# Last layer's operand made inside the attention pipeline, and a step change with later adjacency products and earlier keys

## The edit

The phase `operand3` is gone. The pipeline has two more rounds for step two: one round after a tile's x3, `norm_at` normalizes it (three ScalarE activations, five small GpSimd operations), and one round later `last_at` transposes it, multiplies it with Wg3 (loaded into the space of `ua`) and evicts the product. `Ha` shares its space with the operand `V` of the adjacency products, so the products of the first 22 tiles go to a buffer in DRAM and come back in one transfer at round `tiles + LATE`; the last four are written into `Ha` directly. Step two's adjacency products begin LATE = 5 rounds later than the tile number says (one before). At the step change the first 22 key tiles are read back at round NT, the other four are copied straight from PSUM, and queries and keys are made ahead of the other dense product of the tile.

```diff
--- before.py
+++ after.py
@@ -46,6 +46,7 @@
 BLK = (0, 4, 7, 10)
 AGG = (0, 7, 14, 20, 26)
 LAG = 4
+LATE = 5
 POINT, GAP, GOAL, MASS, BELOW = 0, 2, 3, 4, 5
 
 
@@ -116,6 +117,7 @@
         xo_d = nc.dram_tensor("xo_d", [NT, P, 2 * D], F32).ap()
         q0_d = nc.dram_tensor("q0_d", [NT, P, P], F32).ap()
         kq_d = nc.dram_tensor("kq_d", [NT, P, 2 * P], F32).ap()
+        h3_d = nc.dram_tensor("h3_d", [NT, P, D], F32).ap()
         tiled = lambda d: d.rearrange("(t p) c -> t p c", p=P)
         xin_t, x1_t, x2_t, x3_t = (tiled(d) for d in (xin, x1_d, x2_d, x3_d))
 
@@ -484,6 +486,8 @@
             U = ab("U", [P, NPAD])
             PT = [ab(f"PT{k}", [P, 2, max(WIDE[k::2]) * P]) for k in range(2)]
             junk_y = ab("junk_y", [P, D], mybir.dt.uint8)
+            junk_x = ab("junk_x", [P, D], mybir.dt.uint8)
+            stat3 = ab("stat3", [P, 2, 8])
             nmax = ab("nmax", [P, 2])
             Zs = ab("Zs", [P, 2])
             rz = ab("rz", [P, 4])
@@ -521,6 +525,8 @@
             zin = [xt, xn]
             y, x2b = xo[:, :, 0:D], xo[:, :, D:2 * D]
             x3b = kq[:, :, 0:D]
+            w3 = ua[:, :, 0:D]
+            hT3, h3o, cn3 = ub[:, :, 0:D], ub[:, :, D:2 * D], uc[:, :, 0:D]
             halves = lambda ap: ap.rearrange("p (h c) -> p h c", h=2)
 
             tiles = 2 * NT
@@ -530,11 +536,16 @@
             search_at = lambda i: shown(i - 2)
             turn_at = lambda i: shown(i - 3)
             post_at = lambda i: shown(i - 4)
-            agg_at = lambda i: i if 0 <= i < NT else i - 1 if NT <= i - 1 < tiles else None
-            sent_at = lambda i: agg_at(i - 1)
-            rounds = NT + LAG + NT + 4
             first = lambda n: n is not None and n < NT
             second = lambda n: n is not None and n >= NT
+            agg_at = lambda i: i if 0 <= i < NT else i - LATE if NT <= i - LATE < tiles else None
+            sent_at = lambda i: agg_at(i - 1)
+            norm_at = lambda i: post_at(i - 1) - NT if second(post_at(i - 1)) else None
+            last_at = lambda i: post_at(i - 2) - NT if second(post_at(i - 2)) else None
+            rounds = NT + LAG + NT + 6
+            early = NT - LAG
+            spread = [b for i in range(rounds + 1) for b in [last_at(i)] if b is not None and i <= tiles + LATE]
+            kept = len(spread)
             turned = lambda i: sum(first(sent_at(k)) or first(post_at(k)) for k in range(i))
             dense_g = lambda i: sum(first(sent_at(k)) for k in range(i))
             dense_x = lambda i: sum(first(post_at(k)) for k in range(i))
@@ -560,6 +571,10 @@
                 t_ready, z_step, zg_done, y1_done = s("t_ready"), s("z_step"), s("zg_done"), s("y1_done")
                 y_ready, c_ready, x_step, x3_done = s("y_ready"), s("c_ready"), s("x_step"), s("x3_done")
                 ln_a, ln_p = s("ln_act"), s("ln_pool")
+                ln3_a, ln3_p, normed3 = s("ln3_act"), s("ln3_pool"), s("normed3")
+                tp3_done, hT3_ready, d3_done, h3_copied = s("tp3_done"), s("hT3_ready"), s("d3_done"), s("h3_copied")
+                w3_in, h3_in = s("w3_in"), s("h3_in")
+                h3_out = [s("h3_out0"), s("h3_out1")]
                 max_ready, exp_done, probs_ready = s("max_ready"), s("exp_done"), s("probs_ready")
                 search, rnd, fixed_done, consts = s("search_step"), s("round_step"), s("fixed_done"), s("consts")
                 init, bracketed = s("bracket_step"), s("bracketed")
@@ -617,18 +632,35 @@
                                 sp.dma_start(xo_d[X], xo[:, X % 2]).then_inc(xo_out[X % 2], 16)
                                 sp.wait_ge(kq_copied, X + 1)
                                 sp.dma_start(kq_d[X], kq[:, X % 2]).then_inc(kq_out[X % 2], 16)
+                            if i == NT:
+                                for q in range(2):
+                                    sp.wait_ge(kq_out[q], 16 * (early // 2))
+                                sp.wait_ge(lg_done, SLOTS * NT)
+                                sp.dma_start(K2[:, 0:early * P].rearrange("p (t i) -> p t i", i=P),
+                                             kq_d[0:early, :, 0:P].rearrange("t p i -> p t i")).then_inc(ops_in, 16)
+                                load_q(NT)
+                                load_q(NT + 1)
                             if X == NT - 1:
                                 for q in range(2):
-                                    sp.wait_ge(kq_out[q], 16 * (NT // 2))
                                     sp.wait_ge(xo_out[q], 16 * (NT // 2))
-                                sp.dma_start(K2[:].rearrange("p (t i) -> p t i", i=P),
-                                             kq_d[:, :, 0:P].rearrange("t p i -> p t i")).then_inc(ops_in, 16)
-                                load_q(NT)
-                                load_q(NT + 1)
                                 sp.dma_start(Hc[:], xo_d[:, :, D:2 * D].rearrange("t p c -> p t c")).then_inc(hc_in, 16)
+                            if i == NT + LAG:
+                                sp.wait_ge(uc_done, NT)
+                                sp.wait_ge(ub_done, NT)
+                                sp.dma_start(w3, Wg3.rearrange("(c p) f -> p c f", p=P)).then_inc(w3_in, 16)
                             if second(X):
                                 sp.wait_ge(x3_done, X - NT + 1)
                                 sp.dma_start(x3_t[X - NT], x3b[:, X % 2]).then_inc(x3_out[X % 2], 16)
+                            W = last_at(i)
+                            if W is not None and W < kept:
+                                sp.wait_ge(h3_copied, W + 1)
+                                sp.dma_start(h3_d[W], h3o[:, W % 2]).then_inc(h3_out[W % 2], 16)
+                            if i == tiles + LATE:
+                                for q in range(2):
+                                    sp.wait_ge(h3_out[q], 16 * sum(b % 2 == q for b in spread))
+                                sp.wait_ge(agg_copied, tiles)
+                                sp.dma_start(Ha[:, 0:kept], h3_d[0:kept].rearrange("t p c -> p t c")).then_inc(h3_in, 16)
+                        sp.wait_ge(h3_in, 16)
                         for q in range(2):
                             sp.wait_ge(x3_out[q], 16 * (NT // 2))
 
@@ -667,6 +699,7 @@
                                 pe.wait_ge(q_in[t % 2], 16 * (t // 2 + 1))
                                 if t == NT:
                                     pe.wait_ge(ops_in, 16)
+                                    pe.wait_ge(kq_copied, NT)
                             if SLOTS * t + k >= 1:
                                 pe.wait_ge(lg_copied, SLOTS * t + k)
                             w = WIDE[k] * P
@@ -735,10 +768,29 @@
                                     if dense_g(i + 1):
                                         pe.wait_ge(zt_copied, dense_g(i + 1))
                                         pe.wait_ge(v_copied, dense_g(i + 1))
+                                    xaT3 = gx[:, D:2 * D].rearrange("p (c i) -> p c i", c=DC)
+                                    product(misc[:, 0:P], [wkk[:, c] for c in range(DC)], xaT3, P)
+                                    product(misc[:, P:2 * P], [wqq[:, c] for c in range(DC)], xaT3, P).then_inc(qk_done, 1)
                                     product(dense, xaT, uc, 2 * D).then_inc(uc_done, 1)
-                                    product(misc[:, 0:P], [wkk[:, c] for c in range(DC)], gx[:, D:2 * D].rearrange("p (c i) -> p c i", c=DC), P)
-                                    product(misc[:, P:2 * P], [wqq[:, c] for c in range(DC)], gx[:, D:2 * D].rearrange("p (c i) -> p c i", c=DC),
-                                            P).then_inc(qk_done, 1)
+                                W = last_at(i)
+                                if k == 1 and W is not None:
+                                    pe.wait_ge(normed3, W + 1)
+                                    if W >= 1:
+                                        pe.wait_ge(hT3_ready, W)
+                                    else:
+                                        pe.wait_ge(kq_copied, NT)
+                                    for c in range(DC):
+                                        last = nc.tensor.transpose(misc[:, c * P:(c + 1) * P], cn3[:, W % 2, c * P:(c + 1) * P], ident[:])
+                                    last.then_inc(tp3_done, 1)
+                                if k == 2 and W is not None:
+                                    pe.wait_ge(hT3_ready, W + 1)
+                                    if W >= 1:
+                                        pe.wait_ge(h3_copied, W)
+                                    else:
+                                        pe.wait_ge(w3_in, 16)
+                                        pe.wait_ge(xo_copied, NT)
+                                    hT = hT3[:, W % 2]
+                                    product(dense, [hT[:, c * P:(c + 1) * P] for c in range(DC)], w3, D).then_inc(d3_done, 1)
                                 if n is not None:
```

(56 more changed lines are left out.)

## What the kernel has to compute

```python
def _layernorm(x, axis=-1, eps=1e-05):
    m = jnp.mean(x, axis=axis, keepdims=True)
    v = jnp.var(x, axis=axis, keepdims=True)
    return (x - m) / jnp.sqrt(v + eps)
...
    def _adj_from_feats(Xa, W1, W2, W3):
        Q = Xa @ W1
        K = Xa @ W3
        logits = Q @ W2 @ K.T / TAU
        idx = jnp.argsort(-logits, axis=1)
        vals = jnp.take_along_axis(logits, idx, axis=1)
        csum = jnp.cumsum(jax.nn.softmax(vals, axis=1), axis=1)
        k_i = jnp.sum(csum < P_NUC, axis=1) + 1      # P_NUC = 0.9
        ...
        return jax.nn.softmax(masked, axis=1)
...
    # _L2_gnn_ref, STEPS = 2; Rf, Rb are S + I scaled by its row and column sums
    Xf, Xb, Xa = (X, X, X)
    Z = jnp.zeros_like(X)
    for s in range(STEPS):
        A = _adj_from_feats(Xa, W1, W2, W3)
        Xf = Rf @ Xf
        Xb = Rb @ Xb
        Xa = A @ Xa
        Z = Z + (Xf @ U1[s] + Xb @ U2[s] + Xa @ U3[s])
    Y = X + Z
    ...
    return (Y - mu) / jnp.sqrt(var + LN_EPS) * gamma + beta

    # _L3_gnn_ref
    support = x @ weight
    return (1.0 - ts) * support + ts * (adj @ support)

h = jnp.maximum(_layernorm(x, axis=-1), 0.0)
x = x + _L0_gnn_ref(h, adj, L0_gnn_W, L0_gnn_b)
h = jnp.maximum(_layernorm(x, axis=-1), 0.0)
x = x + _L1_gnn_ref(h, adj, L1_gnn_weight)
h = jnp.maximum(_layernorm(x, axis=-1), 0.0)
x = x + _L2_gnn_ref(h, adj, ...)
h = jnp.maximum(_layernorm(x, axis=-1), 0.0)
x = x + _L3_gnn_ref(h, adj, L3_gnn_t, L3_gnn_weight)
```

## Where the time went without the edit

| | us |
|---|---|
| median of 3 runs | 3963.76 (3961.23 to 3964.24) |
| profiled execution, its own time | 3962.56 |
| its span in the trace | 3960.8 |
| TensorE busy | 3227.6 (81%) |
| VectorE busy | 2525.5 (64%) |
| ScalarE busy | 1895.9 (48%) |
| GpSimd busy | 912.6 (23%) |
| search pass on VectorE, L1025, 208 times | 767.0, 3687 ns each |
| adjacency products of step two, L688, 1352 times | 616.1, 607 ns each |
| VectorE waiting for GpSimd's brackets, 2100 to 3512 us (waits) | 2.3 |
| first product of layer three starts (chain of waits) | 3660.32 |

### One profiled run, no edit

The page is one execution under the profiler, slowest core; times in us unless marked ns, Lnnn a source line. Parts: engine busy times, 40 slices in busy tenths (PEclk is TensorE's granted clock), DMA queues, the critical chain, the costliest instruction groups (busy, mean ns, idle before and its releaser), DMA issues. The chain is left out here.

```text
span 3960.8 us, 41430 instructions
## 1 busy us (share of the span) xinstructions
PE 3227.6 (81%) x13212; PEld 2327.1 (59%) x13212; DVE 2525.5 (64%) x3692; ACT 1895.9 (48%) x2318; POOL 912.6 (23%) x2268
## 2 busy tenths in 40 slices
PE   3399989996999999999886878776887784446999
PEld 2288878884677677767532444443444443334888
DVE  5533310004989999999508999999999999941000
ACT  2211111115788787878325655554665565514000
POOL 1222211111122121212102323232333232322111
PEclk9999999997999999999998989888998897765999
DMA  8644434432122221212141111111111110001444
GB/s 289 225 160 153 158 124 160 164 127 77 52 62 60 62 61 58 64 56 60 43 123 43 51 48 52 36 48 35 52 49 48 48 34 9 8 17 64 160 170 150
DMA packets 129558, 342.24 MB, mean 86 GB/s; under 512 B 14272, under 2 KB 85376, under 8 KB 116096
## 3 DMA queue, kind: packets, MB, share of 16 engines
q1 hardware_dynamic: 129408, 340.40, 26.3%
HBM read 307.97 MB, written 32.37 MB: 86 GB/s over the span
## 5 line engine op out<-in xcount | busy, mean ns | idle before, releaser
L1025 DVE SCALAR_TENSOR_TENSOR U<-E,trial 128x3327 f32<-128x3327 f32 x208 | 767.0, 3687 | 0.0
L649 PE MATMUL bank<-Hc,PT 128*128 128x256 f32 x2704 | 643.0, 390 | 46.5 <-ACT PT L788 46.5
L649 PEld LDWEIGHTS bank<-Hc,PT 128*128 128x128 f32 x2704 | 527.2, 196 | 173.4 <-ACT PT L788 60.6
L688 PE MATMUL bank<-big,adj 128*128 128x512 f32 x1352 | 616.1, 607 | 0.0
L662 PE MATMUL tr<-ident,E 128*128 128x128 f32 x1352 | 206.5, 297 | 437.8 <-DVE E L1074 437.8
L788 ACT ACTIVATE PT<-tr 128x1024 f32<-128x1024 f32 x208 | 178.5, 858 | 690.6 <-PE tr L662 689.7
L321 PE MATMUL bank<-big,adj 128*128 128x256 f32 x2028 | 451.3, 383 | 39.2 <-DMA adj<-adjT 39.2
L756 ACT ACTIVATE junk<-E,neg_c 128x3327 uint8<-128x3327 f32 x156 | 479.1, 3071 | 5.1
L756 ACT ACTIVATE junk<-E,neg_3c 128x3327 uint8<-128x3327 f32 x156 | 477.9, 3063 | 0.0
L688 PEld LDWEIGHTS bank<-big,adj 128*128 128x128 f32 x1352 | 252.9, 193 | 344.6 <-issue 344.5
L662 PEld LDWEIGHTS tr<-ident,E 128*128 128x128 f32 x1352 | 177.4, 154 | 469.1 <-DVE E L1074 451.2
(11 more groups left out here) (178 smaller groups left out, 3674.4 us busy)
## 6 DMA issues: line engine op xcount, KB each, us to landing
adj<-adjT SPq DMA_DIRECT2D x39, 1664.0 KB, 6.9
E<-adjT SPq DMA_DIRECT2D x39, 1664.0 KB, 6.8
adj<-adjT SPq DMA_DIRECT2D x104, 448.0 KB, 3.4
adj<-adjT SPq DMA_DIRECT2D x104, 384.0 KB, 3.4
adj<-adjR SPq DMA_DIRECT2D x13, 1664.0 KB, 8.0
E<-adjR SPq DMA_DIRECT2D x13, 1664.0 KB, 8.5
xt<-x_d SPq DMA_DIRECT2D x78, 128.0 KB, 6.5
xt<-xin SPq DMA_DIRECT2D x52, 128.0 KB, 6.8
```

The source lines that it names most:

```text
L649: last = mm(axp[:, 0:D], PT[k % 2][:, h, i * P:(i + 1) * P], Hc[:, j], start=(k == 0 and h == 0 and i == 0), stop=(k == SLOTS - 1 and h == ...
L688: last = mm(agg[:, 0:w], adj[:, j], rhs[:, j], start=(j == 0), stop=False)
L1025: V_.scalar_tensor_tensor(out=U[:, 0:N], in0=e, scalar=point, in1=e, op0=ALU.is_ge, op1=ALU.mult, accum_out=found))
```

## Forecast, written ahead of the run

The prediction took VectorE to pace the attention steps, with nothing to do at the two seams where the change acts. Sum: 3963.8 - 75 - 100 + 4 = 3793 us, range 3774 to 3820.

## Measured

Run time went down by 3.4%.

The changed kernel takes 3827.92 us (median of 4, 3826.86 to 3830.42), and the kernel before 3962.52 (now the median of 4 runs): a ratio of 0.9661, 95% interval 0.9644 to 0.9678. That is 134.6 us less, where 171 were forecast; 3827.9 lies 8 us above the stated range. The span of the profiled execution is 3825.5 us.

The account below looks back on a forecast made before the run.

Parts of the forecast that it names:

- The step change: Between steps one and two: step two's first row maximum at about 1982 us instead of 2057.2, 75 us saved.
- The operand phase: Between step two's last normalization and layer three: layer three's first product near 3560 us instead of 3660, 100 us saved.
- The price inside step two: Step two's added ScalarE activations, small products and tiny GpSimd operations per tile: 4 us added for collisions.
- The strongest way to the other side: Step two: in-order ScalarE and GpSimd waits make brackets 7 us or more late in 26 rounds; about 3975 us; slower 0.03.

## Looking back

### Why the prediction missed, and where it was right

**The step change, forecast -75 us, was right.** (Step two's adjacency products begin four rounds later than before; the forecast says five.) The forecast read the length of the drained pipeline off the end of step two, where the same transposes and value products stand without adjacency products beside them. The first row maximum of step two came at 1981.0 us instead of 2057.2 (1982 was forecast), and the stretch from step one's last probabilities to step two's first trial fell from 150.2 to 70.5 us. Most of it is TensorE's list: with the adjacency products begun one round late as before, but the rest of the change kept, the gap ahead of that maximum was 96.8 us instead of 35.7, and the kernel took 3886.4 instead of 3827.9 us. The early keys, on which the forecast also put weight, were worth 16.2 us together with the new order of queries and keys.

**The operand phase, forecast -100 us, was right.** From the last probabilities of step two to layer three's first product it is 46.5 us instead of 146.5. Layer three itself takes 300.5 us in both kernels. With the step change alone and the separate phase kept, the kernel took 3888.1 us; so moving the operand into the pipeline brought 60 us net, 100 won at the end and 39 lost in the searches (1423.7 to 1462.7 us).

**The price inside step two, forecast +4 us, was the wrong step: it was +43.3.** The searches of step two, which VectorE paces, grew from 1419.5 to 1462.7 us. The main cause of the miss is the place of the new normalization block in GpSimd's list: with the same five operations moved behind the sum for y, and nothing else changed, the searches took 1424.6 us and the kernel 3791.5 us, which is 36.5 us less than the changed kernel and next to the forecast of 3793.

Two other runs bear this out. With the step change alone, and no operand work in the pipeline, the searches took 1423.7 us: 4.3 of the 43.3 us come with the step change, and the added work with its block behind y costs them 0.8 (1424.55 against 1423.71 us). With the block left ahead of the adjacency sums, but the adjacency products no later than before, they took 1454.6 us, 35 more than in the kernel before.

The forecast took 521.7 us of ScalarE's waits for transposes as slack into which any added operation could sink. (It counted four added ScalarE activations a tile, and there are five, three for the normalization and two that empty PSUM. As all the added work cost 0.8 us with the block behind y, this miscount is not what failed.) It is slack for work, but not for a wait. The new block made GpSimd wait for a sum and a square that ScalarE reaches only after an exponential and a fixed sum (351.9 and 99.0 us in 23 rounds, part of it time in which GpSimd had also waited before, at another place), and ScalarE then waited for GpSimd's y, 204.5 us in 23 rounds. Two prices came of it, and they add up to the 43:

- VectorE waits for brackets, the start intervals that GpSimd makes for its searches, 24.5 us instead of 7.6. One case is tile 38: the search of tile 37 was short, with one MAX8 round, and the first trial of tile 38 then waited 2.94 us; in the kernel before it did not wait. With the block moved behind y, 15.3 us of wait were left, so about half of these 17 us do not go with the move. What they come from is not shown; in that run they were offset, as VectorE was busy 2.6 us less than in the kernel before and the searches grew by 5.1 us in all.
- VectorE is busy 1388.1 us instead of 1361.6 with the same instructions on the same data. GpSimd's adjacency sums, 256 elements wide, used to fall on changing places of VectorE's search, often under a MAX8, where both kept their length (3.63 and 0.72 us). Now they begin just ahead of a search pass in 24 of 26 rounds, and 24 of 130 passes take 4.22 us instead of 3.68, where 4 did before. The passes are 11.0 of the 26.5 us. The rest is mostly in VectorE's small operations: the comparison behind a pass took 0.56 us in such a round and 0.17 otherwise. The forecast's sum had 4 us for this in all. With the block put between the adjacency sums and y, the wait for brackets was down to 10.6 us, but 29 passes were slow and the kernel took 3810.7 us; VectorE's busy time was 21.5 us above that of the kernel before, so the collisions alone are about 20 us.

The Trainium skill states the rule for the second price, in "SBUF — State Buffer", section "Who interferes with whom": a VectorE instruction with two SBUF inputs contends with a GpSimd instruction that reads SBUF, the pair of ports that they share is an exclusive lock, the order of issue decides which of them blocks, and a VectorE instruction with at most one SBUF input outside the 2-port modes does not contend. The trace agrees: the pass of two tensors began at 2732.45 us while a GpSimd sum was running and took 0.54 us more, the sum begun under it took 3.98 instead of 0.72 us, and MAX8 with its one input had a mean of 3627 ns in both kernels. One small instruction with one tensor input was longer too, 0.40 us instead of 0.16; whether it ran in a 2-port mode, no run here shows.

The strongest way to the other side that the forecast named was near this mechanism: brackets made late by in-order waits, by 7 us or more in each of 26 rounds. It was real, but with 17 us of added bracket wait in all rather than some 180, and the contention that came with it, for which the forecast had its 4 us, cost more than the waits. The stated range, up to 3820 us, left 31 us for the whole price; the measured 43 lay outside it.

### What to carry to other kernels

When work is slipped into a tuned pipeline, its operations are cheap and its waits are not: an in-order engine that takes the new block first makes everything behind it wait for the block's latest input. That holds for five operations on a single column as well. Put the new block behind the sends that others wait for; here this alone was worth 36.5 of 3828 us with no operation removed. And ask for every GpSimd operation that moves in time under which VectorE instruction it now falls.

### What the runs showed of the hardware

- A GpSimd operation on a single column can be held nearly as long as one on 256: with a search pass running, the product of 128x1 took 3.57 us instead of 0.19, with the block put between the adjacency sums and y. It ended at 2687.36 us and the pass at 2687.31; the sum of 128x256 that took 3.98 us in the changed kernel ended at 2737.25, and its pass at 2736.67. What a collision costs the GpSimd operation is in both cases about the rest of VectorE's pass.
- The cost is lopsided. The pass lost 0.54 us when it had to wait for a sum, and the sum lost 3.26 us (3.98 against 0.72) when it had to wait for the pass. VectorE paced the stretch, so only the small one reached the time directly, but the large one made GpSimd, and with it y, 3 us later in such a round.
- A VectorE instruction with one tensor input was held as well: the TENSOR_SCALAR on 128x2 just ahead of the pass took 0.40 us instead of 0.16 while GpSimd's first sum was running (2732.14 us in the changed kernel), and its 130 executions in step two's searches 26.4 us instead of 21.6. MAX8, also with one input, kept its length. What holds up the one and not the other, no run here shows.
